# The first two weight pairs computed block by block, without Strassen, while the layer norm of the second half of the tokens still runs

## What was changed

Pairs 0 and 1 no longer use Strassen. For each of the two pairs and each of the four blocks "it" (output half i, token half t), `std` sums 16 matmuls of 128x512 in one bank: 64 a pair in place of 56. `std_out` copies the finished bank into the staging buffers on ScalarE. The four products of token half 1 stand on TensorE's line ahead of or between the transposes of tiles 4 to 7, the four of half 2 behind them. The weights of pairs 0 and 1 are loaded behind tiles 3 and 5 of the input, ahead of tiles 4 and 6. The norms and copies of the front are dealt out anew between VectorE and ScalarE, GpSimd's norm of tile 3 goes to VectorE, and the loop over pairs begins at pair 2, which now is the first to use Strassen.

```diff
@@
 NCH = 4
 CW = 256
 NRING = 7
+NS = 2
@@
             g0, gn = base // 2048, 4 * n // 2048
             ci = 2 * (base // 4096)
             toks = [None, None]
-            for a in ((1, 0) if g == 0 else (0, 1)):
+            for a in (0, 1):
                 sp.need(*[gran[x] for x in range(g0 + a * gn // 2, g0 + (a + 1) * gn // 2)])
                 c0 = (p * 4 + 2 * a) * n
                 toks[a] = sp.do(
@@
         for j in range(NT):
             load_x(j)
+            if j in (3, 5) and next_w[0] < NS:
+                load_ready(-1, 1 + next_w[0])
         load_ready(-1, 4)
         tk_rstd, tk_evac, bank_tok = {}, {}, {}
         TRB = {(0, 0): 0, (0, 1): 1, (1, 0): 2, (1, 1): 3, (2, 0): 4, (2, 1): 5, (3, 0): 6, (3, 1): 7,
-               (4, 1): 0, (5, 1): 1, (7, 1): 2, (4, 0): 3, (6, 1): 4, (5, 0): 5, (6, 0): 6, (7, 0): 7}
+               (4, 1): 4, (4, 0): 5, (5, 1): 6, (5, 0): 7, (6, 1): 4, (6, 0): 5, (7, 1): 6, (7, 0): 7}
         evac_of = {}
         def stats_dve(j):
@@
         def norm_halves(j):
             sbase = j * 32
-            for q in (1, 0):
-                dve.need(tk_rstd[j], tk_x[j], tk_tr[j - 4])
+            for q in ((0, 1) if j < 4 else (1, 0)):
+                dve.need(tk_rstd[j], tk_x[j], tk_tr.get(j - 4))
                 tk_norm[j] = dve.do(lambda e, q=q: e.tensor_scalar(
                     xtm(j)[:, q * 1024:(q + 1) * 1024], xt(j)[:, q * 1024:(q + 1) * 1024],
                     sST[:, sbase + 24:sbase + 25], sST[:, sbase + 27:sbase + 28],
@@
             evac_tr(j, q, line)
+        tk_std, tk_open = {}, {}
+        def std(g, blk, order=(0, 1)):
+            i, j = int(blk[0]) - 1, int(blk[1]) - 1
+            bank = 2 * g + i
+            pe.need(bank_tok.get(bank))
+            pe.need(tk_wr[g][i])
+            for b in order:
+                pe.need(*[evac_of[(4 * j + t, b)] for t in range(4)])
+                rhs = xn[f"{b + 1}{j + 1}"]
+                for k in range(8):
+                    st0, last = b == order[0] and k == 0, b == order[1] and k == 7
+                    def mm(e, k=k, st0=st0, last=last, rhs=rhs, c0=raw_at[g] + (2 * i + b) * 1024 + k * 128):
+                        return e.matmul(ps[bank][:], sW[:, c0:c0 + 128], rhs[:, k * TH:(k + 1) * TH],
+                                        start=st0, stop=last, skip_group_check=True)
+                    tk = pe.do(mm, c_pe if last else None)
+            tk_std[(g, blk)] = tk
+        def std_out(g, blk, place):
+            bank = 2 * g + int(blk[0]) - 1
+            s, q = place
+            act.need(tk_std[(g, blk)])
+            bank_tok[bank] = tk_open[(g, blk)] = act.do(
+                lambda e: e.activation(stg(s, q), ps[bank][:], AF.Copy, bias=0.0, scale=1.0), c_act)
         S(0)
         R(0)
         S(1)
+        negmean_dve(1)
+        N(0)
         R(1)
-        N(0)
+        N_act(1)
         transposes(0)
         S(2)
         negmean_dve(2)
-        N(1)
         transposes(1)
-        E(0, 0)
-        E(0, 1)
         R(2)
         N_act(2)
         transposes(2)
         S(3)
-        E(1, 0)
         R(3)
-        norm(3, pool, c_pool)
+        E(0, 0, dve)
+        E(0, 1, dve)
+        E(1, 0, dve)
         E(1, 1)
         E(2, 0)
+        E(2, 1)
+        norm_halves(3)
+        transposes(3)
+        E(3, 0, dve)
+        E(3, 1, dve)
+        std(0, "11")
         S(4)
         negmean_dve(4)
         R(4)
         N_act(4)
-        transposes(4)
         S(5)
         negmean_dve(5)
         R(5)
+        std_out(0, "11", (2, 0))
         N_act(5)
+        std(0, "21")
+        transposes(4)
+        std(1, "11")
+        transposes(5)
         S(6)
         negmean_dve(6)
+        E(4, 1)
         R(6)
+        std_out(0, "21", (2, 2))
+        E(4, 0, dve)
         N_act(6)
-        E(2, 1, dve)
-        transposes(3)
-        transposes(5)
         S(7)
-        E(3, 0, dve)
+        E(5, 1)
         R(7)
-        E(4, 1)
-        E(5, 1)
+        std(1, "21")
+        transposes(6)
+        E(5, 0, dve)
         norm_halves(7)
-        w_sum(0, 2)
-        transposes(6)
+        transposes(7)
+        std_out(1, "11", (2, 1))
         E(6, 1)
-        transposes(7, (1,))
-        E(7, 1)
+        E(6, 0)
+        E(7, 1, dve)
+        E(7, 0, dve)
+        std_out(1, "21", (2, 3))
+        std(0, "12", (1, 0))
+        std_out(0, "12", (0, 2))
+        std(0, "22", (1, 0))
+        std_out(0, "22", (0, 0))
+        std(1, "12")
+        std_out(1, "12", (0, 3))
+        std(1, "22")
+        std_out(1, "22", (0, 1))
         gran[8] = gran[9] = tk_norm[6]
         gran[10] = gran[11] = tk_norm[7]
-        load_ready(-1, 5)
-        w_sum(0, 5)
-        w_sum(1, 2)
-        w_sum(1, 5)
-        for t in range(4):
-            tile_form(1, t)
-        w_sum(0, 1)
-        E(3, 1)
-        E(4, 0)
-        E(5, 0)
+        for g in range(NS):
+            gran[2 * g] = gran[2 * g + 1] = tk_std[(g, "22")]
+        load_ready(-1, 6)
         for si in range(3):
             form[(si, 2)], form_tok[(si, 2)] = xn["11"], [evac_of[(3, 0)]]
             form[(si, 5)], form_tok[(si, 5)] = xn["22"], [tk_evac["22"][-1]]
-        product((0, 2), 0, 2, 1, 0, [bank_tok[1], *tk_evac["11"]])
-        transposes(7, (0,))
-        E(6, 0, dve)
-        E(7, 0, dve)
-        product((0, 5), 0, 5, 0, 0, [bank_tok[0]])
-        product((1, 2), 0, 2, 4, 1, [bank_tok[4]])
-        product((1, 5), 0, 5, 3, 1, [bank_tok[3]])
-        pe.need(*[bank_tok[x] for x in (2, 5, 6, 7)])
+        for t in range(4):
+            tile_form(1, t)
+        w_sum(NS, 5)
+        w_sum(NS, 2)
+        w_sum(NS, 1)
         for t in range(4):
             tile_form(3, t)
@@
             f_sum(0, 4, OUT4, xn["21"], xn["11"], True, F16, 2, 4096, [*tk_evac["21"], *tk_evac["11"]])
         def late_forms():
+            done = [tk_std[(g, "22")] for g in range(NS)]
             f_sum(0, 6, xn["12"], xn["12"], xn["11"], False, F16, 2, 4096,
-                  [form_tok[(0, 3)][-1], tk_evac["12"][-1]])
-            f_sum(0, 7, xn["21"], xn["21"], xn["22"], False, F16, 2, 4096, [form_tok[(0, 4)][-1]])
+                  [form_tok[(0, 3)][-1], *tk_evac["12"], *done])
+            f_sum(0, 7, xn["21"], xn["21"], xn["22"], False, F16, 2, 4096, [form_tok[(0, 4)][-1], *done])
             for si in (1, 2):
                 for m in (1, 3, 4, 6, 7):
                     form[(si, m)], form_tok[(si, m)] = form[(0, m)], form_tok[(0, m)]
@@
             pool.need(*[tk_o[(g, b)] for b in BLK])
             tk_store[g] = pool.do(
                 lambda e: e.dma_start(d, stg(g % 3).rearrange("p (b t) -> p b t", b=4)), c_st[g % 3], 16)
-            stored[FM[si]["dst"]] = [tk_store[x] for x in range(max(0, g - 2), g + 1)]
+            stored[FM[si]["dst"]] = [tk_store[x] for x in range(g - 2, g + 1) if x in tk_store]
         def load_z(g):
             si, p = pairs[g]
@@
             pool.need(tk_store.get(g - 3), *stored["ZS"])
             tk_z[g] = pool.do(
                 lambda e: e.dma_start(stg(g % 3).rearrange("p (b t) -> p b t", b=4), s), c_zl[g % 3], 16)
+        def std_store():
+            d = dram["X1S"][:, :].rearrange("p (b k t) -> p b k t", b=4, k=16)
+            for s, blks, sel in ((2, ("11", "21"), slice(0, 4, 3)), (0, ("22", "12"), slice(1, 3))):
+                pool.need(*[tk_open[(g, b)] for b in blks for g in range(NS)])
+                for g in range(NS):
+                    tk_store[s - 3 if s else 0] = pool.do(
+                        lambda e, s=s, g=g, sel=sel: e.dma_start(
+                            d[:, sel, g, :], stg(s).rearrange("p (b g t) -> p b g t", b=2, g=2)[:, :, g, :]),
+                        c_st[s], 16)
         SLOT = {3: {5: 4, 2: 5, 1: 0, 6: 6, 7: 3, 3: 1, 4: 2}}
@@
             si, _ = pairs[g]
             a, b, c = banks(g)
-            if g > 1:
-                product((g, 5), si, 5, a, g, [tk_c22.get(g - 2)])
-                product((g, 2), si, 2, b, g, [tk_c11.get(g - 2), tk_s2.get(g - 2)])
+            product((g, 5), si, 5, a, g, [tk_c22.get(g - 2), bank_tok.get(a)])
+            product((g, 2), si, 2, b, g, [tk_c11.get(g - 2), tk_s2.get(g - 2), bank_tok.get(b)])
             if between is not None:
                 phase_c(between)
-            product((g, 1), si, 1, c, g, [tk_e.get(g - 2)])
+            product((g, 1), si, 1, c, g, [tk_e.get(g - 2), bank_tok.get(c)])
             n = FM[si]["nk"] * 128
             for m in (5, 2, 1):
                 gran[w_at(g, m)[0] // 2048] = tk_pe[(g, m)]
@@
         out_first = {}
-        for g in range(NG):
+        std_store()
+        early_forms()
+        for g in range(NS, NG):
             si, p = pairs[g]
             st = FM[si]
             kind = st["kind"]
@@
                 new_forms(si, 6)
             else:
                 phase_a(g)
-                if g > 0:
+                if g > NS:
                     phase_c(g - 1)
                 snap_b(g)
-                if 0 < g < NG - 1:
```

(9 more changed lines are left out.)

## The program it belongs to

```python
xn = layernorm(x)                                  # x: 8192 x 2048, f32
xz = xn @ W_in.T                                   # 2048 -> 2 x 4096
x1, z = split(xz)
x1 = x1 @ conv_w.T                                 # 4096 -> 4096
attn = (x1 * D * silu(z)) @ W_out.T                # 4096 -> 2048
h = relu(xn @ W1.T + b1)                           # 2048 -> 4096
h = relu(h @ W2.T + b2)                            # 4096 -> 4096
out = x + attn + (h @ W3.T + b3)                   # 4096 -> 2048
```

## Where the time went without the edit

| what | before |
|---|---|
| time, median of 3 runs | 1794.38 us (1794.22 to 1794.86) |
| profiled execution, its own time | 1794.6 us |
| its span on the slowest core | 1793.0 us (cores 1790.0 to 1793.0) |
| TensorE busy | 1760.9 us, 98% of the span, 9984 matmuls |
| VectorE busy | 875.1 us, 49% |
| ScalarE busy | 241.5 us, 13% |
| chain that ended last | TensorE 97% |

### Its profile

How to read it: one execution, slowest core, us unless ns; L and a number is a source line. 1 busy time by engine, 2 the same in 40 slices (tenths; PEclk the granted TensorE clock), 3 DMA queues, 4 the chain that set the end, 5 groups by cost and what they waited for, 6 DMA issues and landing times.

```text
span 1793.0 us, 24710 instructions; the slowest of 8 cores (1790.0 to 1793.0 us)
## 1 busy us (share of the span) xinstructions
PE 1760.9 (98%) x9984; PEld 976.1 (54%) x9984; DVE 875.1 (49%) x1108; ACT 241.5 (13%) x374; POOL 156.9 (9%) x175
## 2 busy tenths in 40 slices
PE   3999999999999999999999999999999999999999
PEld 2444444444444444444444444444444888888888
DVE  7744444444444674444444753333333643266443
ACT  5111122222222200000000011111111100000000
POOL 1000000000000000000000000000000111122221
PEclk9999999999999999999999999999999999999999
DMA  9355545544448533333444922333335766897553
GB/s 292 121 152 165 154 143 161 165 143 151 141 132 258 180 134 128 119 113 134 141 141 147 299 81 98 115 118 117 118 105 182 250 142 134 197 260 145 115 113 55
DMA packets 64624, 271.70 MB, mean 152 GB/s; under 512 B 6528, under 2 KB 24448, under 8 KB 49024
## 3 DMA queue, kind: packets, MB, share of 16 engines
q1 hardware_dynamic: 31552, 169.88, 30.5%
q0 software_dynamic: 32416, 91.76, 19.2%
q10 hardware_dynamic: 544, 8.47, 1.6%
HBM read 211.37 MB, written 67.11 MB: 155 GB/s over the span
## 4 chain that ended last, share of the span: by engine, by line
PE 97%; DMA 1%; DVE 1%; issue 0%; ACT 0%; SPq 0%; DVEq 0%; ACTq 0%
PE ps L299 75%; PE ps L868 21%; DVE sST L319 1%; DMA sW<-WO 1%; DMA sF<-X 1%; ACT sM L375 0%; ACT sF L416 0%; PE ps L396 0%; DVE sW L246 0%; DVE sST L322 0%; DVE sF L413 0%; DVE sM L979 0%; DVE sM L341 0%; SPq L184 0%; DVEq L73 0%
## 5 line engine op out<-in xcount | busy, mean ns | idle before, releaser
L299 PE MATMUL ps<-sF,sW 128*128 128x512 bf16 (+1 forms) x6272 | 1356.3, 379 | 0.8 <-ACT sF L416 0.6
L299 PEld LDWEIGHTS ps<-sF,sW 128*128 128x128 f16 x6272 | 613.7, 98 | 741.9 <-issue 4.0
L246 DVE TENSOR_TENSOR sW<-sW 128x1024 f16<-128x1024 f16 (+1 forms) x480 | 440.5, 949 | 166.1 <-DMA sW<-W 123.9
L868 PE MATMUL ps<-sW,sF 128*128 128x256 f16 x3584 | 391.9, 273 | 0.4 <-DVE sW L246 0.3
L868 PEld LDWEIGHTS ps<-sW,sF 128*128 128x128 bf16 x3584 | 350.6, 98 | 41.9 <-issue 0.9
L562 DVE TENSOR_TENSOR sM<-ps,sM 128x512 f32<-128x512 f32 x80 | 55.2, 690 | 331.0 <-ACT sM L557 331.0
L618 DVE TENSOR_TENSOR sM<-ps,sM 128x512 f32<-128x512 f32 (+1 forms) x160 | 109.9, 688 | 119.0 <-PE ps L299 118.8
L557 ACT ACTIVATE sM<-ps 128x512 f32<-128x512 f32 x80 | 47.8, 597 | 601.8 <-PE ps L299 578.2
L246 DVE TENSOR_TENSOR sF<-sF 128x2048 bf16<-128x2048 bf16 (+2 forms) x94 | 104.2, 1170 | 2.0 <-DMA sF<-H2S 1.3
L911 POOL DMA_DIRECT2D OUT<-sM x62 | 74.2, 1238 | 294.1 <-DVE sM L962 119.9
L599 ACT ACTIVATE sM<-sM,sCN 128x512 bf16<-128x512 f32 x64 | 46.1, 722 | 243.4 <-DVE sM L618 243.3
(11 more groups left out here) (35 smaller groups left out, 215.9 us busy)
## 6 DMA issues: line engine op xcount, KB each, us to landing
sW<-W SPq DMA_DIRECT2D x48, 1024.0 KB, 9.7
sW<-WC SPq DMA_DIRECT2D x32, 1024.0 KB, 7.5
sW<-WX SPq DMA_DIRECT2D x32, 512.0 KB, 6.8
sW<-WZ SPq DMA_DIRECT2D x32, 512.0 KB, 6.0
sW<-W SPq DMA_DIRECT2D x32, 512.0 KB, 5.8
sW<-WO SPq DMA_DIRECT2D x16, 1024.0 KB, 8.7
OUT<-sM POOLq DMA_DIRECT2D x62, 256.0 KB, 5.3
X1S<-sM POOLq DMA_DIRECT2D x16, 512.0 KB, 7.5
```

Source lines behind the costliest of these rows:

```text
L246: return line.do(lambda e: e.tensor_tensor(out, a, b, ALU.subtract if sub else ALU.add), c)
L299: return e.matmul(ps[bank][:], sW[:, c0 + k * 128:c0 + (k + 1) * 128], rhs[:, k * TH:(k + 1) * TH], start=st0, stop=last, skip_group_check ...
L868: return e.matmul(ps[bank][:, lo:lo + CW], lhs[:, k * TH + tp * 128:k * TH + (tp + 1) * 128], w[:, k * CW:(k + 1) * CW], start=start, stop ...
```

## Expected

TensorE bounds the kernel from 40.86 us, the layer norm, on VectorE above all, before that. Pairs 0 and 1 end at 63.8 instead of 67.2 us, gaining 3.4 us, less 0.3 us: 1791.3 us, range 1788 to 1795.5.

## On the chip

Change in run time: -0.31%.

| what | before | after |
|---|---|---|
| time, median | 1794.62 us (8 runs) | 1789.11 us (1787.87 to 1790.29, 8 runs) |
| ratio after to before | | 0.9969, 95% interval 0.9960 to 0.9979 |
| span on the slowest core | 1793.0 us | 1787.7 us (cores 1784.4 to 1787.7) |
| TensorE busy | 1760.9 us, 9984 matmuls | 1761.8 us, 10000 matmuls |
| VectorE busy | 875.1 us | 868.0 us |

The kernel is faster by 5.5 us, 0.31%. TensorE does 16 matmuls more and is busy for 0.9 us longer; the gain lies in time in which it used to stand still.

A forecast was written before the change was run, and what follows sets the result against it.

The forecast's parts named there:

- The first product at about 28 us: Front: tile 3's statistics from 21.75 us, about 2.7 us, norm 1.53, transposes, copy 0.69; first half ready at about 28 us.
- Enough for TensorE to do from then on: From about 28 us: 64 matmuls and the transposes of tiles 4 to 7 occupy TensorE while VectorE finishes the statistics.
- 3.4 us for the 16 additional matmuls: Pairs 0 and 1: the added 2 x 8 matmuls cost about 0.215 us each, 3.4 us in all.
- Pairs 0 and 1 ending at 63.8 us after and 67.2 us before: End of the matmuls of pairs 0 and 1: 67.2 us before, about 63.8 us after, a gain of 3.4 us.
- The transposes of tiles 4 to 7: Term in the end of pairs 0 and 1: 64 transposes at 0.08 us add 5.1 us.
- the low clock: Term in the end of pairs 0 and 1: 2.5 us added for the low clock at the start.
- 0.3 us taken off for the first Strassen pair: Pair 2: its first products, which no products 6 and 7 cover, cost 0.3 us of the gain.
- The counter-case: Early products in pieces between norm waits, low clock for all 64, extra matmuls not repaid: about 1797 us; slower 0.13.
- VectorE's relief: VectorE saves the sums and corrections of pairs 0 and 1, so pair 2's forms should be ready in time; no size given.

## Afterwards

### Why the prediction was right, and where its sum was off

The main cause of the 5.5 us: TensorE begins its dense work 12.5 us earlier on the mean of the cores (27.36 in place of 39.85 us), with 64 matmuls for the first half of the tokens in time in which it had waited for the norms of the second half. With only these matmuls put back behind the transposes the kernel took 1802.36 us, in place of 1789.11 us with them early, and more than the 1794.62 us of before. The earlier weight loads are a necessary half of it: with the weights loaded behind all input tiles, and nothing else changed, the first product started at 33.46 us and the kernel took 1796.27 us.

The forecast was 1791.3 us, a gain of 3.1 us; 1789.11 us came, inside the range of 1788 to 1795.5 us. The mechanism was right, and the errors of the sum nearly all lay on one side. Point by point:

- The first product at about 28 us: 27.56 us on the core that the profile shows. Right, in part by luck. It rested on the statistics, the norm and the copy of tile 3 as their rows show them, not on how busy the engines were on the mean. But the statistics came 1.58 us earlier than before, at 20.17 in place of 21.75 us, and three copies of earlier tiles, 1.82 us, stood between them and the norm; the sum had neither, and they nearly cancel.
- Enough for TensorE to do from then on: right with nothing to spare. On the slowest core it waited once, 0.50 us, up to the loop over pairs; on four other cores it also waited 0.21 to 1.36 us for the norm of tile 7. So it isn't TensorE alone that sets the time there: with 15 matmuls fewer for the first half of the tokens, those for the second half started at 46.38 in place of 46.72 us, because TensorE then waited for the norms of tiles 6 and 7.
- 3.4 us for the 16 additional matmuls: too simple. 15 matmuls left out for the second half of the tokens brought 3.38 us; 15 left out for the first half brought nothing. So of the 16 the 8 for the second half cost about 8 x 0.216 = 1.7 us, and the 8 for the first half go into time that would be idle without them (an estimate from these runs; none leaves out just these 16).
- Pairs 0 and 1 ending at 63.8 us after and 67.2 us before: this was the mis-sized step. The loop started at 61.39 us on the slowest core, 2.4 us sooner than forecast. The transposes of tiles 4 to 7 were put at 0.08 us each, 5.1 us, from a row in a stretch where the clock was changing (mean clock 0.54 from 40 to 45 us, the line below this list); at full clock 16 of them took 37.33 - 36.44 = 0.89 us, 0.056 us each, and all 64 about 3.7 us. That is 1.4 us. The first product came 0.44 us sooner, and the low clock cost 1.97 us, not 2.5 us. The side of before was 0.4 us later than its sum: ScalarE's copy of pair 2's bank, which follows 112 matmuls, began at 67.84 us, and in the changed kernel that operation begins 0.26 us behind the last matmul that it needs.
- 0.3 us taken off for the first Strassen pair: it lost next to nothing; 40 matmuls there took 8.77 us, 0.219 us each.
- The counter-case, early products in pieces with the clock low all along: it didn't come, since the products and transposes stand nearly back to back. In the run with 15 matmuls fewer for the first half, where they don't, it did in part: on four of six cores the 64 matmuls for the second half took 15.5 to 15.9 us in place of 13.8 us, with a granted clock of 0.50 from 45 to 50 us on the core looked at, and the kernel with 3.24 us of work less was no faster. Some luck is in this too: one core of the changed kernel had a wait of 1.36 us there and kept the full clock.

The stretch from which the price of the transposes came, kernel before (busy time of TensorE, its weight loads, VectorE, ScalarE and GpSimd, then the clock, DMA share and GB/s):

```profile
40.00:45.00 5.00, 4.41 (x20) 1.91 (x18) 5.00 (x9) 5.00 (x6) 0.00 (x0) 0.54 0.99 325
```

The sum that closes, between the slowest core before and the slowest after: the first product 13.30 us earlier, less 3.45 us for 16 more matmuls, 3.09 us for 56 more transposes that now lie behind the first product, 0.50 us of waiting and 0.33 us more at the low clock (1.97 against 1.64 us) = 5.93 us. Measured where equal work is left: 6.05 us. All 16 matmuls are in this sum because the waiting that is left stands in it as a term of its own.

The Trainium skill, "TensorE: Matmul & The Clock Gate", in the section "Wait — 56ns, not 53.3ns?", gives 55.6 ns from start to start for 128 columns and 215.7 ns for 512 at full clock. This trace agrees: 0.056 and 0.216 us. By an estimate, 64 x (0.080 - 0.0556) us, its figure for the transposes would have brought the forecast about 1.5 us nearer.

VectorE's relief, 7.1 us less of work without the sums and corrections of two pairs, is a small part at most. On the slowest core of the kernel before, TensorE lost 0.05 us to all waits between 45 and 75 us; on five other cores it lost 0.86 to 1.12 us, 0.78 us of it in one wait for VectorE's correction of pair 1, which the changed kernel doesn't have. Core 0:

```profile
59.48 6.85 PE L299 MATMUL ps<-sF,sW 128*128 128x512 f16 x31 [0.78 <-DVE sM L562]
```

That wait is 0.5 us of the 6.03 us that were won where equal work is left, on the mean of the eight cores. The kernel that kept the relief but had the early products late was the slowest of all, 1802.36 us.

### What to carry to other kernels

Where a fast algorithm needs all of its input and its front is idle, run the first pieces by the plain one on the input that is there: in this kernel the extra arithmetic cost only what did not fit into the idle time. Move the loads of what these pieces need ahead as well, or the gain is gone (1796.27 us here): pieces that wait for their weights also hold up what stands behind them on every engine's line. Size such a filler so that it ends about when the chain beside it does, and place it without holes: more of it would move the end (not tried here), less of it gained nothing and cost the clock on some cores.

### What was not expected of the hardware

Less work on TensorE made the work behind it slower. With 15 early matmuls left out (and their result not computed), core 0 had TensorE busy for 2.51 of 5 us from 40 to 45 us, and the granted clock was 0.50 from 45 to 50 us; its 64 matmuls for the second half of the tokens took 62.48 - 46.57 = 15.91 us, where each core of the changed kernel took 13.81 us. Core 3 of the same run was busy for 2.15 of these 5 us and kept the full clock, 13.81 us. The low clock goes with the waits, not with the missing matmuls as such: with the first half complete and 15 matmuls left out of the second, one core waited 1.49 and 1.36 us there, and its 49 matmuls took 11.24 us in place of 10.57 us on the other cores, with a granted clock of 0.66 from 45 to 50 us. Why some cores keep the clock stays open.

The cost of the low clock differs from core to core in one execution: the first 32 early matmuls were listed with 7.07 us on two of the eight cores of the changed kernel and with 9.04 us on the slowest. In the kernel before, the first eight matmuls of 128x512 took 1.89 us on some cores and 3.57 us on others. A term of 2 us for it, read on one core, is no better than that.
